# Two idle multiplications instead of eighteen during the norms of an eight-stage kernel

## The chip, the cores and the metric

The kernel runs on 8 cores of one Trainium2 chip, in two dies of four cores. Core c has batch c of the input and all the weights, and no core waits for another. A time is the device time of the slowest core in microseconds (us), from start to end of one execution. Each core has TensorE (PE; its weight loads are listed as PEld), VectorE (DVE), ScalarE (ACT), GpSimd (POOL) and SyncE (SP), which here only issues DMAs. Each engine works through its own list of instructions in order, and waits at semaphores for the others.

## The reference, cut to what matters

Eight blocks with the same frame around each, on 512 tokens of width 128 per core:

```python
def _layernorm(x, axis=-1, eps=1e-05):
    m = jnp.mean(x, axis=axis, keepdims=True)
    v = jnp.var(x, axis=axis, keepdims=True)
    return (x - m) / jnp.sqrt(v + eps)
...
x = x + _layernorm(_L0_attn_ref(_layernorm(x, axis=-1), ...), axis=-1)
x = x + _layernorm(_L0_ffn_ref(_layernorm(x, axis=-1), ...), axis=-1)
...
x = x + _layernorm(_L3_ffn_ref(_layernorm(x, axis=-1), ...), axis=-1)
```

The blocks are l0attn (gated attention with a small state space part and a feed-forward), l0ffn (six layers of windowed attention and feed-forward), l1attn (attention), l1ffn (two layers of windowed attention and feed-forward), l2attn (a selective state space block with a convolution), l2ffn (a mixture of eight experts), l3attn (linear attention with decay) and l3ffn (a feed-forward quantised to four bits). The multiplications that this case is about compute nothing of it: no result of theirs is read.

## The kernel before, in words

The 512 tokens lie in four tiles of 128 partitions. Each block is a stage with a function of its own (`stage_l0_attn`, `local_layers` for l0ffn and l1ffn, and so on). Between two stages stands `stage_norms` (lines 216 to 292): VectorE takes statistics of the last stage's result y tile by tile (L235, L239), ScalarE the deviation (L230), VectorE normalises (L248) and adds to x (L253), and then the same once more for the next stage's input, which becomes the new y (the last L248). The first of them, norms_first, has the second half alone, the last one the first half alone. The order on every engine is that of the program text, written by hand: all stages' parts one after the other. SyncE fetches the weights of later stages when the place they go to is free.

During `stage_norms` TensorE has no real work. It waits for the statistics of the first tile and then multiplies a tile of ones by the identity:

```python
            eng.wait_ge(*V.at(passes[0], "stats", 0))
            for _ in range(KEEP_AWAKE):
                nc.tensor.matmul(C.ps[:, 0, 0:P], C.ident[:, :], C.ones[:, :], start=True, stop=True)
```

This is line 288, at eight places (norms_first, and the norms after each stage but the last). The same constant governs a ninth place, in `stage_l2_attn`, between the input projections (L1940) and the products that wait for xcT (L1950):

```python
        for _ in range(KEEP_AWAKE):
            nc.tensor.matmul(ps[:, 0, 0:P], C.ident[:, :], C.ones[:, :], start=True, stop=True)
        eng.wait_ge(*A.at("xcT", 1))
```

In these stages ScalarE copies the projections to xi (L1824), VectorE convolves them (L1864, L1867), and ScalarE makes xcT of that (L1830).

What follows each place on TensorE: in l0attn, l1attn, l2attn, l2ffn and l3attn four transposes of the normalised tiles (`pe_turn`, L200) into one bank, which ScalarE copies to hT or y0T, and then the projections (L574, L1679 and L1680, L1940, L2171, L2362). In l0ffn and l1ffn TensorE first waits for GpSimd's preparations (L785 to L810) and then transposes (L1309) and projects (L1315). In l3ffn it transposes weights (L2499, L2503), and later the quantised input (L200).

Of the kernel before, what the change touches and what calls it, by code (L numbers as in the profile page):

```python
# [215 lines left out]
def stage_norms(nc, C, plan, name, before, add=True, then=True, twice=False):  # L216
# [64 lines left out]
    def pe(eng):  # L281


        if then:
            eng.wait_ge(C.filled, FILLS)
# [3 lines that stand above are left out]
# [4 lines left out]


FILLS = 7
KEEP_AWAKE = 18


def fill_constants(nc, C):
# [1466 lines left out]
def stage_l2_attn(nc, C, plan, start):  # L1766
# [167 lines left out]
    def pe(eng):  # L1934
# [7 lines left out]

        for _ in range(KEEP_AWAKE):
            nc.tensor.matmul(ps[:, 0, 0:P], C.ident[:, :], C.ones[:, :], start=True, stop=True)
# [801 lines left out]
```

## Time and profile before

| what | value |
|---|---|
| runs: median (lowest to highest) | 1177.72 us (1176.48 to 1178.95), n = 2 |
| the profiled execution | 1175.26 us |
| its span on the slowest core, core 2 | 1173.5 us |
| spans of all cores | 1156.4 to 1173.5 us |
| granted TensorE clock, cores 2 and 3 | 0.887 and 0.889 |
| granted TensorE clock, the other cores | 0.906 to 0.907 |
| busy on core 2: PE, DVE, ACT, POOL | 81%, 70%, 55%, 40% |

Times of rows count from the start of the core's span. The busy share of an engine is an average over stages that have different limits. The granted clock is the share of full speed that TensorE was allowed: 1.00 is 2.4 GHz and 0.50 is 1.2 GHz. Each fp32 product shows as two passes, so that the 18 multiplications of a place are 36 in the rows. A busy TensorE in the trace is not one at its peak, and a row that merges several instructions gives their start and the time they cover.

### The profile page before, as it was taken

To read this page: it belongs to the slowest core of one execution; us is meant where nothing else is said; L and a number is where in the kernel's file an instruction comes from. 1 tells how busy PE (TensorE), PEld (TensorE's weight loads), DVE (VectorE), ACT (ScalarE), POOL (GpSimd) and SP (SyncE) were. 2 spreads that over 40 slices of the span, in tenths; PEclk is the share of its full clock that TensorE was granted. 3 is DMA by queue.
4 is the path that set the end of the run, shared out by engine and by line. 5 is a ranking of instruction groups with operands and counts; after the bars stand their busy time and mean duration, and the time that the engine had idled before them with its cause. 6 is when DMAs were issued, how large, how long until landed. Compare 5 with 4: busy or idle time off the path is not lost. (4 is left out here: it accounts for less than half of the span.)

```text
span 1173.5 us, 21014 instructions; the slowest of 8 cores (1156.4 to 1173.5 us)
## 1 busy us (share of the span) xinstructions
PE 951.4 (81%) x8296; PEld 730.1 (62%) x8313; DVE 825.8 (70%) x1702; ACT 645.3 (55%) x1367; POOL 474.1 (40%) x353
## 2 busy tenths in 40 slices
PE   6896659999999999999998798488778858778643
PEld 5675447687778777776776455367666646546532
DVE  3565378888889888878883564577733786488866
ACT  2542348978888897889776333377745302121131
POOL 2343144666646746656552000454401426276000
PEclk8899779999999999999998789689978767778975
DMA  7000110020020110110000401100013000000000
GB/s 234 2 1 1 41 56 1 2 94 1 2 94 2 57 39 1 58 38 2 2 1 1 155 1 30 40 1 2 1 37 122 0 1 20 1 0 1 1 0 9
DMA packets 4608, 33.84 MB, mean 29 GB/s; under 512 B 416, under 2 KB 1440, under 8 KB 2080
## 3 DMA queue, kind: packets, MB, share of 16 engines
q1 hardware_dynamic: 4512, 32.51, 8.4%
q8 instruction: 67, 1.10, 0.4%
q14 instruction: 29, 0.24, 0.1%
HBM read 32.25 MB, written 0.26 MB: 28 GB/s over the span
## 5 line engine op out<-in xcount | busy, mean ns | idle before, releaser
L1315 PE MATMUL ps<-l0ffn_wqkv_upper,l0ffn_hT 128*96 128x512 f32 (+1 forms) x384 | 133.5, 429 | 22.8 <-ACT l0ffn_pr L911 14.5
L815 POOL TENSOR_TENSOR l0ffn_rq<-l0ffn_rq,l0ffn_r 128x1024 f32<-128x1024 f32 x48 | 115.2, 2400 | 61.4 <-DVE l0ffn_r L1118 61.4
L911 ACT ACTIVATE l0ffn_pr<-ps,l0ffn_negmax,l0ffn_rn 128x96 f32<-128x96 f32 x384 | 126.3, 467 | 14.3 <-DVE l0ffn_negmax L1134 13.9
L828 POOL TENSOR_TENSOR l0ffn_pr<-l0ffn_pr,l0ffn_rec 128x768 f32<-128x768 f32 x48 | 70.6, 1470 | 135.7 <-DVE l0ffn_rec L1143 135.7
L1315 PEld LDWEIGHTS ps<-l0ffn_wqkv_upper,l0ffn_hT 128*96 128x96 f32 (+1 forms) x384 | 60.9, 181 | 44.8 <-ACT l0ffn_pr L911 24.8
L1315 PE MATMUL ps<-l0ffn_wqkv_lower,l0ffn_hT 128*128 128x512 f32 (+1 forms) x192 | 77.0, 401 | 0.0
L1114 DVE TENSOR_TENSOR l0ffn_rq<-ps,l0ffn_tables_scaled 128x1024 f32<-128x1024 f32 x48 | 58.6, 1221 | 21.1 <-ACT l0ffn_squares L890 18.5
L1149 DVE COPY l0ffn_va<-ps 96x512 f32<-96x512 f32 x96 | 63.0, 676 | 10.6 <-PE ps L1315 10.1
L1375 PE MATMUL ps<-ident,l0ffn_pr 128*96 128x128 f32 x384 | 52.5, 281 | 18.8 <-ACT l0ffn_aoT L925 18.8
L288 PE MATMUL ps<-ones,ident 128*128 128x128 f32 x288 | 43.1, 321 | 24.4 <-DVE bn_st L235 24.4
L957 ACT ACT_TABLE_LOAD x48 | 61.6, 1283 | 0.8
L1100 DVE TENSOR_REDUCE l0ffn_n_or_least<-l0ffn_squares 128x16 f32<-128x1024 f32 x48 | 58.1, 1211 | 5.1 <-ACT l0ffn_squares L890 5.1
L1118 DVE TENSOR_TENSOR l0ffn_r<-ps,l0ffn_tables_scaled 128x512 f32<-128x512 f32 x96 | 61.3, 680 | 0.0
L1375 PEld LDWEIGHTS ps<-ident,l0ffn_pr 128*96 128x96 f32 x384 | 42.8, 129 | 28.6 <-ACT l0ffn_aoT L925 23.8
L890 ACT ACTIVATE l0ffn_squares<-ps 128x512 f32<-128x512 f32 x96 | 51.8, 591 | 11.9 <-PE ps L1315 8.1
L288 PEld LDWEIGHTS ps<-ones,ident 128*128 128x128 f32 x288 | 41.7, 235 | 25.7 <-issue 25.7
L918 ACT ACTIVATE l0ffn_pT<-ps 96x1024 f32<-96x1024 f32 x48 | 49.2, 1026 | 14.6 <-PE ps L1375 14.6
L230 ACT ACTIVATE bn_ve<-bn_mv,eps 128x4 f32<-128x4 f32 x16 | 4.8, 297 | 94.4 <-DVE bn_mv L239 94.4
L1131 DVE TENSOR_REDUCE l0ffn_negative<-ps 128x8 f32<-128x768 f32 x48 | 45.8, 954 | 14.4 <-PE ps L1365 13.2
L1388 PEld LDWEIGHTS ps<-l0ffn_pT,l0ffn_va 96*64 96x64 f32 x1536 | 48.7, 140 | 11.3 <-ACT l0ffn_pr L911 4.6
L459 POOL TENSOR_TENSOR l0attn_pr<-l0attn_pr,l0attn_rec 128x512 f32<-128x512 f32 x32 | 33.3, 1040 | 55.4 <-DVE l0attn_rec L542 55.2
L1343 PE MATMUL ps<-ident,l0ffn_rq 128*128 128x128 f32 x384 | 49.0, 276 | 7.8 <-POOL l0ffn_rq L815 6.9
(472 smaller groups left out, 2573.4 us busy)
## 6 DMA issues: line engine op xcount, KB each, us to landing
weights<-in_l0ffn_qkv SPq DMA_DIRECT2D x6, 1600.0 KB, 8.1
weights<-in_l0ffn_rest SPq DMA_DIRECT2D x6, 1049.0 KB, 6.5
weights<-in_l2ffn SPq DMA_DIRECT2D x1, 2288.0 KB, 11.0
weights<-in_l3attn SPq DMA_DIRECT2D x1, 2209.0 KB, 17.1
weights<-in_l2attn SPq DMA_DIRECT2D x1, 1990.0 KB, 10.0
weights<-in_l0attn SPq DMA_DIRECT2D x1, 1712.0 KB, 10.3
weights<-in_l1ffn_qkv SPq DMA_DIRECT2D x2, 832.0 KB, 10.6
weights<-in_l1ffn_rest SPq DMA_DIRECT2D x2, 793.0 KB, 12.8
```

Of the source, the lines that this page charges most:

```text
L288: nc.tensor.matmul(C.ps[:, 0, 0:P], C.ident[:, :], C.ones[:, :], start=True, stop=True)
L815: nc.gpsimd.tensor_tensor(rq[:, u], rq[:, u], r2[:, u % 2], ALU.add).then_inc(*G(i, "rot", u))
L828: nc.gpsimd.tensor_tensor(pr[:, n % 4], pr[:, n % 4], rec[:, n % 4, :].unsqueeze(2).to_broadcast([P, 8, NK]), ALU.mult).then_inc(*G(i, "pr ...
L890: nc.scalar.activation(sq[:, u % 2, hf * 512:(hf + 1) * 512], C.bank(bank["qk"][u] + hf), ACT.Square).then_inc(*A(i, "sq", u, hf))
L911: nc.scalar.activation(pr[:, n % 4, h, :], score(n)[:, h // 4, h % 4, :], ACT.Exp, bias=nm[:, n, h:h + 1], scale=over_query(n)[:, h // 4, ...
L957: nc.scalar.activation(early[:, k:k + 1], C.ones[:, 0:1], function).then_inc(*A(i, "early", k))
L1100: nc.vector.tensor_reduce(n2_or_least[:, x, :, 0], sq[:, x, :].rearrange("p (h e) -> p h e", h=H), AX, ALU.add).then_inc(*V(i, "n2sum", u))
L1114: nc.vector.tensor_tensor(dst, banks, cs.unsqueeze(1).to_broadcast([P, H, E]), ALU.mult).then_inc(*V(i, "cos", u))
L1118: last = nc.vector.tensor_tensor(dst[:, :, a:a + E // 2], banks[:, :, b:b + E // 2], sn[:, a:a + E // 2].unsqueeze(1).to_broadcast([P, H, ...
L1149: nc.vector.tensor_copy(va[0:NK, j, hf * 512:(hf + 1) * 512], C.bank(bank["V"][m], NK)).then_inc(*V(i, "va", m))
L1315: product = nc.tensor.matmul(out, hT[:, part, at:at + n], w[:, col:col + 512], start=(k == 0), stop=(k == 2))
L1375: product = nc.tensor.transpose(ps[0:NK, bank["pT"][n] + h // 4, h % 4 * P:(h % 4 + 1) * P], pr[:, n % 4, h, :], C.ident[:, :])
```

## The change

One constant:

```diff
-KEEP_AWAKE = 18
+KEEP_AWAKE = 2
```

No instruction changes its place. On TensorE each of the nine places has 2 multiplications of ones instead of 18; the lists of the other four engines are the same. The first of the two places shown is TensorE's list at the norms before l2attn and in l2attn's beginning. In these rows, 128x512 and the like are the shapes of the results, and x4 counts the products.

```order
 L1428 MATMUL ps<-l1ffn_hnT,weights 128x256 x2
 L1440 MATMUL ps<-weights,l1ffn_hid 128x128 x6
-L288 MATMUL ps<-ones,ident 128x128 x18
+L288 MATMUL ps<-ones,ident 128x128 x2
 L200 MATMUL ps<-ident,y 128x128 x4
 L1940 MATMUL ps<-l2attn_y0T,weights 128x512 x4
-L1944 MATMUL ps<-ones,ident 128x128 x18
+L1944 MATMUL ps<-ones,ident 128x128 x2
 L1950 MATMUL ps<-weights,l2attn_xcT 128x256 x2
 L1951 MATMUL ps<-weights,ident 128x256
```

Both bursts of this place shrink, the one in the norms and the one between the projections and the products of xcT. The second place is the end of l2attn and the norms before l2ffn.

```order
 L2031 MATMUL ps<-ident,l2attn_yt 128x128 x2
 L1997 MATMUL ps<-weights,l2attn_gT 128x128 x2
-L288 MATMUL ps<-ones,ident 128x128 x18
+L288 MATMUL ps<-ones,ident 128x128 x2
 L200 MATMUL ps<-ident,y 128x128 x4
 L2171 MATMUL ps<-l2ffn_hT,weights 128x512 x2
```

Here the transposes of y (L200) come right behind the ones, so that they start when both the ones are through and y is there.

## Rows read from the trace of the kernel before

**Rows 1.** The cores: us from first to last instruction, mean granted clock.

```profile
core 0: 1164.2 us, clock 0.906
core 2: 1173.5 us, clock 0.887
```

**Rows 2.** Lines 288 and 1944, core 2: durations in ns (min/median/max), first and last start.

```profile
L288 PE MATMUL ps<-ones,ident x288: 274/275/553, 4.5 to 1118.6; 128*128 128x128 f32 x144
L1944 PE MATMUL ps<-ones,ident x36: 273/308/308, 886.3 to 890.9; 128*128 128x128 f32 x36
```

**Rows 3.** Two pieces of the chain of waits, core 2: start us, us, what.

```profile
886.46 4.75 PE ps L1944 x36
...
971.51 6.86 PE ps L288 x36
```

**Rows 4.** Timeline of TensorE, core 2, norms_l0attn: start us, us, work, idle before.

```profile
129.89 4.26 PE L288 MATMUL ps<-ones,ident 128*128 128x128 f32 x36 [1.20 <-DVE bn_st L235]
140.67 0.66 PE L1309 MATMUL ps<-ident,y 128*128 128x128 f32 x2 [6.53 <-POOL l0ffn_hid L810]
```

**Rows 5.** Stretches of core 2: engines' busy us, then clock, DMA share, GB/s.

```profile
137.40:140.60 3.20, 0.00 (x0) 0.00 (x0) 0.00 (x0) 0.07 (x1) 3.13 (x8) 0.50 0.00 0
675.70:682.70 7.00, 6.57 (x25) 2.79 (x24) 4.86 (x11) 0.60 (x1) 0.00 (x0) 0.98 0.00 0
891.00:906.00 15.00, 15.00 (x64) 10.42 (x63) 2.71 (x5) 7.35 (x10) 0.00 (x0) 0.81 0.02 5
971.50:976.20 4.70, 4.69 (x22) 4.70 (x23) 4.02 (x24) 0.55 (x3) 0.00 (x0) 0.50 0.39 122
976.60:986.00 9.40, 8.65 (x42) 5.83 (x40) 3.79 (x12) 3.18 (x7) 6.78 (x5) 0.81 0.00 0
1027.30:1030.90 3.60, 3.59 (x17) 3.60 (x18) 3.20 (x19) 0.30 (x1) 0.00 (x0) 0.50 0.00 0
1031.50:1045.00 13.50, 12.15 (x39) 6.62 (x39) 10.43 (x23) 5.55 (x10) 11.35 (x27) 0.81 0.00 0
```

**Rows 6.** Timeline of TensorE, core 2, the beginning of l3ffn.

```profile
1119.29 0.83 PE L2499 MATMUL ps<-ident,weights 128*128 128x128 f32 x6 [0.41 <-DVE y L248]
...
1128.80 1.12 PE L200 MATMUL ps<-ident,l3ffn_xq 128*128 128x128 f32 x4 [8.35 <-DVE l3ffn_xq L393]
```

**Rows 7.** Timeline of TensorE, core 2, norms_l0ffn and the beginning of l1attn.

```profile
656.96 4.26 PE L288 MATMUL ps<-ones,ident 128*128 128x128 f32 x36 [0.93 <-DVE bn_st L235]
663.21 0.63 PE L200 MATMUL ps<-ident,y 128*128 128x128 f32 x4 [1.99 <-DVE y L248]
664.77 1.19 PE L1679 MATMUL ps<-l1attn_hT,weights 128*128 128x512 f32 x2 [0.93 <-ACT l1attn_hT L1610]
```

**Rows 8.** Timeline of TensorE, core 2, the first products of l0attn.

```profile
18.14 2.07 PE L574 MATMUL ps<-l0attn_hT,weights 128*128 128x512 f32 x2 [0.93 <-ACT l0attn_hT L467]
```

**Rows 9.** Timeline of TensorE, VectorE and ScalarE, core 2, the beginning of l2attn.

```profile
882.76 3.70 PE L1940 MATMUL ps<-l2attn_y0T,weights 128*128 128x512 f32 x8 [0.75 <-ACT l2attn_y0T L1820]
...
884.68 0.49 DVE L1864 TENSOR_SCALAR l2attn_cv<-l2attn_xi,weights 128x512 f32<-128x512 f32 x1 [3.44 <-ACT l2attn_xi L1824]
...
890.32 0.72 ACT L1830 ACTIVATE l2attn_xcT<-l2attn_cv,weights 128x512 f32<-128x512 f32 x1 [1.94 <-DVE l2attn_cv L1867]
```

**Rows 10.** Timeline of VectorE and TensorE, core 2, norms_l2attn into l2ffn.

```profile
976.50 1.11 DVE L248 TENSOR_SCALAR y<-x,bn_mv,bn_rs 128x128 f32<-128x128 f32 x4
...
978.19 0.70 PE L200 MATMUL ps<-ident,y 128*128 128x128 f32 x4
```

**Rows 11.** Timeline of ScalarE and VectorE, core 2, the beginning of l3attn.

```profile
1035.00 0.57 ACT L2278 ACTIVATE l3attn_hT<-ps 128x512 f32<-128x512 f32 x1
...
1037.01 0.69 DVE L2310 TENSOR_TENSOR l3attn_tm<-ps,weights 128x512 f32<-128x512 f32 x1 [1.19 <-PE ps L2362]
```

**Rows 12.** Stretches of core 0, columns as in group 5.

```profile
660.00:690.00 30.00, 26.30 (x85) 14.68 (x85) 16.43 (x38) 5.15 (x9) 2.14 (x4) 0.60 0.45 140
...
878.00:938.00 60.00, 47.55 (x270) 36.71 (x270) 37.84 (x69) 27.90 (x44) 21.39 (x13) 1.00 0.24 78
```

## The prediction

> **What bounds the kernel.** By the page's engine line TensorE is the busiest engine, but it pauses too, and the chain of waits passes from engine to engine: what a change is worth has to be read stage by stage. The view of the cores says whose stages count. The run ends with core 2, at 1173.5 us and a mean granted clock of 0.887; core 0 of the same die is done at 1164.2 us with 0.906 [rows 1]. The profiled execution took 1175.26 us, 1.76 us more than core 2's span. The sum below is made against it; the median of the runs shown, 1177.72 us, lies 2.46 us above.
>
> The multiplications of ones show as 288 passes of line 288 (eight norms, 36 each, since each fp32 product shows as two passes) and 36 of line 1944 in the middle of l2attn [rows 2]. The chain of waits holds two of the nine bursts, with 6.86 and 4.75 us [rows 3]. Read naively, that is 11.6 us to be had. But the chain names the work that ended last, and not how close behind it the next one stood. That is looked up at each place.
>
> **What the change removes.** Of the 36 passes at each place four stay; 288 go in all. Nothing is added, nothing is moved. So there are two prices: how long a burst holds up real work (a gain), and what TensorE's granted clock does if the engine idles instead (a loss). The loss is priced from rows of like work at either clock. 1.00 is 2.4 GHz and 0.50 is 1.2 GHz; long stretches of core 2 stand at 0.81, between the two.
>
> *Four places cost nothing.* After norms_l0attn the burst ends at 134.15, and the next product starts at 140.67, when TensorE has waited 6.53 us for GpSimd's preparations [rows 4] and the clock has already fallen to 0.50 [rows 5]. The norms ahead of the other local-attention stage, l1ffn, have the same pattern. The cover is that GpSimd work; without it the first pairs of products would be about 1 us slower at each place. At norms_first the engine waits for weights anyway. After norms_l3attn the first products transpose weights for which nobody waits, and the next that count start at 1128.80, after 8.35 us of idling, at 1.12 us for four transposes [rows 6]. This is the price of four transposes at the low clock.
>
> *norms_l0ffn, ahead of l1attn.* Four transposes take 0.63 us here and the first two projections 1.19 us, mostly at full clock. With four passes left, the engine idles from about 657.5 to 663.2 [rows 7], nearly as long as ahead of the two low stretches above. I take the clock as fallen: 1.12 − 0.63 = 0.49 us for the transposes; and 2.07 us, what the first two 512-column products of l0attn took at the low clock [rows 8], − 1.19 = 0.88 us. ScalarE and VectorE wait for both. **+1.37 us.** At the most the delay also costs the high stretch from 675.7 to 682.7, with 6.57 us of products [rows 5]: 6.6 us more. At the least nothing, if the clock holds.
>
> *norms_l1ffn, ahead of l2attn.* Again 0.49 for the transposes. Of the eight passes of projections (3.70 us, so 0.93 a pair) only the first pair stands on the path: VectorE's convolution waits for ScalarE's copy of it, and the others hide behind the convolution, which runs from 884.68 until ScalarE takes its last part at 890.32 [rows 9]. 2.07 − 0.93 = 1.14. **+1.63 us**; at the least nothing.
>
> *The burst of line 1944.* By the chain it ends at 891.21, and xcT, for which the next products wait, at 890.32 + 0.72 = 891.04 [rows 3, 9]: it holds up 0.17 us at most. Behind it lie 15 us in which TensorE is busy without a gap at 0.81 [rows 5]. Without the burst the engine idles for up to 4 us there, less if the projections run slower. If the clock falls, the first part of the 15 us runs at 0.50. How long a part, I take from the two dense bursts that began at the low clock and saw it rise: 4.7 us (from 971.5) and 3.6 us (from 1027.3) [rows 5]. A microsecond at 0.50 does the work of 0.62 us at 0.81, a loss of 0.38. 4.7 × 0.38 = **+1.8 us**, with the longer of the two, as the cautious choice where nothing else tells them apart; at the least −0.17, at the most double.
>
> *norms_l2attn, ahead of l2ffn.* This burst ran at 0.50 itself and does hold up work: y is complete at 976.50 + 1.11 = 977.61, the transposes start at 978.19 [rows 10]. That gives 0.58 us, and 0.42 goes back as they take 1.12 instead of 0.70. But the clock rose during the burst, and the next 9.4 us ran at 0.81 with TensorE busy for 8.65 of them [rows 5]. Now this work has to run until the clock rises: the mean of 4.7 and 3.6 is 4.1 us, × 0.38 = 1.6. **+1.4 us**; −0.58 at the least.
>
> *norms_l2ffn, ahead of l3attn.* The same clock [rows 5], but the transposes are hidden: ScalarE comes to the copy of hT only at 1035.00, behind a table load and two small operations. VectorE then waits 1.19 us for the first projections, so their speed counts [rows 11]: **+1.6 us**; nothing at the least.
>
> The sum is 1.37 + 1.63 + 1.8 + 1.4 + 1.6 = 7.8 us. 1175.26 + 7.8 = **1183 us**, 0.7% more. All lowest values together give −0.75, 1174.5 us. The highest are 7.8, the lost stretch of 6.6 and the last three terms doubled (4.8): 19.2, or 1194.5 us.
>
> **Rivals.** *The 0.81 goes, and the kernel is faster.* Core 2 holds 0.81 from 891 to 906, where core 0 is at 1.00 [rows 5, 12], and it ends 9.3 us later [rows 1]. The eight passes ahead of line 1944 still took 0.46 us each, so the level came down between them and 891: in the burst. If the burst is the straw that brings it, core 2 will run as core 0 does: 1164.2 + 1.76 = 1166, and on it the losses. At full clock a low microsecond costs 0.5, so with the shorter stretch of 3.6 us for l2ffn and l3attn, no fall at line 1944 and the 0.6 us gained, they are 1.37 + 1.63 + 3.6 − 0.6 = 6: 1172 us. It decides once 9.3 us exceed the losses. For it speaks the place of the onset; against it that the projections stay, and that core 0 ran the same burst and kept 1.00. Chance 0.2. The Trainium skill (TensorE: Matmul & The Clock Gate, Part 1, "Seeing it yourself") tells of a current limit that brings a whole die to a clock between the two levels, and says that operands of all ones do not trip it. By that rule the 0.81 stays, and the time is 1183. Core 0, of the same die, was spared [rows 12], so the trace does not bear out the whole die; what ones do, no row shows.
>
> *The clock holds.* If four passes are enough, only the hold-ups of 0.58 and 0.17 us go: 1174.5 us. For it: not every pause in the rows is followed by a fall, the 2 us between the burst and the transposes ahead of l1attn were not [rows 7]. Against: the new gaps are two to three times that. Chance 0.1. The same page, "Why this matters for your kernels", warns of idle gaps between bursts of products, because the engine then drops to the half clock. By that rule this rival falls away and the sum stays; the trace agrees for 137.4 to 140.6, 0.50 after a pause [rows 5].
>
> *More is lost than the first products.* Every delay also shifts what is later done at which clock. If the high stretch at 675.7 is lost, it is 1183 + 6.6 = 1190 us. For it: core 0, at the same place in the program, had a mean of only 0.60 from 660 to 690 [rows 12]. Against: the shift of 1.4 us is a fifth of that stretch. Chance 0.16.
>
> *The bursts are on the path, as the chain has them.* Then 11.6 us go: 1163.7 us. Against: y and xcT were there 0.76 and 0.17 us before the bursts ended [rows 3, 9, 10]. Chance 0.02.
>
> **Numbers.** The forecast, 1179 to 1187, gets 0.52. The range 1171 to 1192 takes in the first rival's 1172, the second and most of the third, and leaves out the far ends. Two per cent, about what a measurement of this kernel can tell from no change, is 23.6 us; all the cases lie inside. Faster by that 0.01, within 0.97, slower 0.02.
>
> **What would show it.** In the changed kernel: four passes at each place; transposes of about 1.1 us ahead of l1attn, l2attn and l2ffn; the first projections of l1attn and l2attn at about 1 us a pass; 0.50 in the first microseconds behind xcT, of l2ffn and of l3attn; both local-attention stages as before. It is wrong if these stretches show 1.00, if no core shows 0.81 any more, or if a stage without a named step changes by over 2 us.

## The result and the profile after

The changed kernel took 1170.24 us in the median of 28 executions, against 1178.93 us for the kernel before in the same series: a ratio of 0.9934, with a 95% interval from 0.9921 to 0.9948. By the mark of two per cent it is no difference; by the interval it is 0.7% faster. The forecast was 1183 us, 0.7% slower, with a range from 1171: wrong in its sign, and the median lies 0.8 us below the range. (Executions in which a whole die was disturbed are left out of the ratios, and those above 1210 us out of the counts of pairs below, but not out of the medians.)

The first view is again that of the cores. These are three rows of the changed kernel; its profiled execution took 1171.14 us.

```profile
core 0: 1162.8 us, clock 0.893
core 1: 1169.4 us, clock 0.889
core 2: 1164.5 us, clock 0.893
```

Against [rows 1]: core 2 is 9 us faster though its mean clock rose by no more than 0.006, and the slowest core is now another, core 1. All eight clocks lie between 0.889 and 0.893, so no pair of cores stands apart any more. The next rows are the stretches of core 2 that answer to [rows 5] (columns as there).

```profile
676.00:690.00 14.00, 13.29 (x59) 6.99 (x58) 9.58 (x21) 4.66 (x9) 0.00 (x0) 0.88 0.00 1
882.00:886.00 4.00, 3.25 (x6) 1.34 (x5) 0.02 (x1) 1.20 (x2) 2.47 (x5) 0.50 0.98 315
891.00:906.00 15.00, 12.99 (x64) 9.10 (x64) 3.14 (x6) 8.13 (x11) 0.00 (x0) 1.00 0.02 6
971.50:976.20 4.70, 2.00 (x5) 1.21 (x6) 2.54 (x9) 1.93 (x4) 1.52 (x2) 0.50 0.00 0
```

The third row is the result in one line: the 15 us from 891 ran at 1.00 where they had run at 0.81. The second is the price: the projections just before ran at 0.50, with the DMA share at 0.98. Here is TensorE's timeline of the changed kernel, core 2, at the five places that I had priced (columns as in [rows 4]).

```profile
656.98 0.68 PE L288 MATMUL ps<-ones,ident 128*128 128x128 f32 x4 [0.93 <-DVE bn_st L235]
663.23 1.08 PE L200 MATMUL ps<-ident,y 128*128 128x128 f32 x4 [5.56 <-DVE y L248]
665.24 2.08 PE L1679 MATMUL ps<-l1attn_hT,weights 128*128 128x512 f32 x2 [0.93 <-ACT l1attn_hT L1610]
...
881.27 1.09 PE L200 MATMUL ps<-ident,y 128*128 128x128 f32 x4 [5.57 <-DVE y L248]
883.11 5.85 PE L1940 MATMUL ps<-l2attn_y0T,weights 128*128 128x512 f32 x8 [0.75 <-ACT l2attn_y0T L1820]
888.80 0.61 PE L1944 MATMUL ps<-ones,ident 128*128 128x128 f32 x4
892.40 1.13 PE L1950 MATMUL ps<-weights,l2attn_xcT 128*128 128x256 f32 x4 [2.99 <-ACT l2attn_xcT L1830]
...
973.46 1.09 PE L200 MATMUL ps<-ident,y 128*128 128x128 f32 x4 [5.05 <-DVE y L248]
975.29 3.78 PE L2171 MATMUL ps<-l2ffn_hT,weights 128*128 128x512 f32 x4 [0.75 <-ACT l2ffn_hT L2075]
...
1024.11 1.09 PE L200 MATMUL ps<-ident,y 128*128 128x128 f32 x4 [5.05 <-DVE y L248]
1026.18 6.00 PE L2362 MATMUL ps<-l3attn_hT,weights 128*128 128x512 f32 x8 [0.99 <-ACT l3attn_hT L2278]
```

After 5.0 to 5.6 us of idling the four transposes take 1.08 to 1.09 us instead of 0.63 to 0.72, and the projections behind them run at the low clock too. The slow products that I forecast are there. What I did not forecast as the likeliest is that the 0.81 would go, and what I did not foresee at all is in the table: the time from one stage's first pass of ones to the next's, in us, over the cores.

| stage | before, cores without 0.81 | before, core 2 | after, all cores |
|---|---|---|---|
| l0ffn | 526.8 to 528.3 | 527.1 | 526.9 to 528.8 |
| l1attn | 76.7 on four, 74.0 and 75.1 on two | 72.4 | 72.1 to 72.2 on five, 73.9 to 74.1 on three |
| l1ffn | 144.7 on four, 143.4 and 146.0 on two | 145.8 | 145.9 to 146.0 |
| l2attn | 89.6 to 90.0 | 96.4 | 92.2 |
| l2ffn | 48.1 | 55.8 | 50.7 |
| l3attn | 85.4 to 85.6, once 88.7 | 85.8 | 87.6 to 88.7 |

So there are two accounts. A core that runs into the 0.81 loses 6.4 us in l2attn and 7.7 us in l2ffn, 14 us in all; the change takes that away. And against the cores that had no 0.81, every core now takes 2.2 us more in l2attn, 2.6 in l2ffn and about 2.2 in l3attn; there the change costs. In l1attn four of the eight cores gain 2.6 to 4.6.

### The profile page after: what moved, and what is told of

The parts are those of the page before. It is cut to its first block and busy times, and to the rows that moved or that the text cites. A ratio compares the mean times of both kernels' runs of the same rounds, so it can differ in the third digit from the quotient of the medians.

```text
span 1169.4 us, 20455 instructions; the slowest of 8 cores (1162.8 to 1169.4 us)
## 1 busy us (share of the span) xinstructions
PE 910.0 (78%) x8025; PEld 684.9 (59%) x8025; DVE 824.0 (70%) x1702; ACT 646.7 (55%) x1367; POOL 473.4 (40%) x353
## 5 line engine op out<-in xcount | busy, mean ns | idle before, releaser
L918 ACT ACTIVATE l0ffn_pT<-ps 96x1024 f32<-96x1024 f32 x48 | 49.3, 1026 | 14.4 <-PE ps L1375 14.4
L1141 DVE TENSOR_REDUCE l0ffn_sm<-l0ffn_pr 128x8 f32<-128x768 f32 x48 | 44.9, 936 | 13.9 <-ACT l0ffn_pr L911 13.5
L1388 PE MATMUL ps<-l0ffn_pT,l0ffn_va 96*64 96x64 f32 x1536 | 53.7, 226 | 0.0
```

The source lines that it names most:

```text
L1388: product = nc.tensor.matmul(ps[r:r + 64, bank["O"][n], o:o + BQ], va[0:NK, 2 * t + b, v:v + E], pT[0:NK, n % 2, h % 2 * 4 + h // 2, b * B ...
```

## The experiments

The kernel before is compared on the same chip in each series. KEEP_AWAKE stays one number; where the edit reads `KEEP = {...}`, the places named have a number of their own. Two theories stood against each other. **Theory A**: the burst of line 1944 is what brings the 0.81, as the prediction's first rival had it. **Theory B**: the burst of norms_l1ffn keeps the clock at 1.00 for the eight projections of l2attn, and these, dense and at full clock while the weights of l2ffn and l3attn stream in, bring it. The burst of line 1944 would then only follow.

The last column counts how often a pair of cores (0 and 1, 2 and 3, 4 and 5, 6 and 7) ran a whole execution with a mean clock at least 0.011 below the highest of that kernel's cores, wherever in the program it lost it. On the chip of the first series the pair 4 and 5 had 0.81 at other places with every kernel, so it is left out there.

| kernel | median us | ratio to before (95%) | pairs low |
|---|---|---|---|
| the change | 1170.24 | 0.9934 [0.9921, 0.9948] | 0 of 104 |
| *series 1: before* | 1186.77 | | 58 of 81 |
| e1: line 1944 alone at 2 | 1186.81 | 1.0022 [0.9974, 1.0069] | 13 of 27 |
| e2: norms_l1ffn alone at 2 | 1180.92 | 0.9973 [0.9933, 1.0013] | 2 of 30 |
| e3: all norms at 2, line 1944 at 18 | 1183.97 | 0.9957 [0.9892, 1.0022] | 0 of 27 |
| e4: the change, three norms at 18 | 1183.24 | 0.9968 [0.9895, 1.0041] | 3 of 27 |
| *series 2: before* | 1187.44 | | 25 of 40 |
| e5: the change again | 1182.74 | 0.9896 [0.9803, 0.9990] | 3 of 12 |
| e6: all at 18, loads later | 1167.94 | 0.9874 [0.9766, 0.9982] | 2 of 16 |
| e7: norms_l0ffn alone at 2 | 1177.20 | 0.9969 [0.9906, 1.0032] | 24 of 40 |
| e8: e6 and e7 together | 1163.36 | 0.9834 [0.9776, 0.9893] | 0 of 16 |
| *series 3: before* | 1177.87 | | 37 of 92 |
| e9: the change, loads later | 1170.10 | 0.9969 [0.9925, 1.0013] | 0 of 36 |
| e10: only norms_l1ffn and line 1944 at 18 | 1178.89 | 1.0022 [0.9992, 1.0052] | 16 of 40 |
| e11: e6 again | 1163.66 | 0.9908 [0.9867, 0.9948] | 4 of 40 |

### e1: line 1944 alone

```diff
-KEEP_AWAKE = 18
+KEEP_AWAKE, KEEP = 18, {'before_xcT': 2}
-        for _ in range(KEEP_AWAKE):
+        for _ in range(KEEP["before_xcT"]):
```

> Only the burst of line 1944 shrinks from 18 to 2; the eight norms keep 18. Theory A (that burst brings the 0.81 level, and its loss is the whole gain): no core shows 0.81 in l2attn, l2ffn and l3attn, l2attn takes about 90 us and l2ffn about 48 on every core, and the time is about 1167 us, below the changed kernel, as nothing else is lost. Theory B (the burst of norms_l1ffn brings it, by keeping the clock at 1.00 for the eight projections while weights stream in): 0.81 stays on two cores or more, l2attn about 96 and l2ffn about 56 there, and the time is about 1178 us. Theory C (the gain comes from l1attn, 76.7 us on most cores before and 72.1 after): l1attn stays at about 76 here and the time is 1178 us.

Measured: 1186.81 us, no difference. TensorE's timeline of e1, core 2, and a stretch of the same core:

```profile
889.88 0.61 PE L1944 MATMUL ps<-ones,ident 128*128 128x128 f32 x4
894.68 2.07 PE L1950 MATMUL ps<-weights,l2attn_xcT 128*128 128x256 f32 x4 [4.19 <-ACT l2attn_xcT L1830]
896.54 1.06 PE L1951 MATMUL ps<-weights,ident 128*128 128x256 f32 x2
897.39 1.51 PE L1950 MATMUL ps<-weights,l2attn_xcT 128*128 128x256 f32 x4
```

```profile
898.00:906.00 8.00, 8.00 (x25) 4.64 (x24) 0.00 (x0) 3.93 (x5) 0.00 (x0) 0.81 0.00 1
```

Cores 2 and 3 have the 0.81 without the burst. It comes less often (13 of 27 pairs against 58 of 81), so the burst may have a part in it, which nine executions do not settle; but it is not the straw: Theory A falls. The rows show something else as well. With the burst of the norms whole, the projections are done early, TensorE idles for 4.19 us, and the first products of xcT then run at the low clock: 2.07 us for four passes, against 1.13 at 1.00. Cores without 0.81 take 92.4 us for l2attn in e1, 2.4 more than before. This is the term of +1.8 that I had for this gap.

### e2 and e3: the projections at the low clock

```diff
-KEEP_AWAKE = 18
+KEEP_AWAKE, KEEP = 18, {'before_xcT': 18, 'norms_l1ffn': 2}
```

> Only the burst of norms_l1ffn shrinks to 2; line 1944 and the other norms keep 18. Theory A: 0.81 stays, and the time is 1178 us plus up to 1.6 for the slower first projections of l2attn, about 1179. Theory B: 0.81 goes, l2ffn takes 48 us on every core and the time is about 1167 + 1.6 = 1169 us. Theory C: 1178 us with l1attn at 76 us on most cores.

```diff
-KEEP_AWAKE = 18
+KEEP_AWAKE, KEEP = 2, {'before_xcT': 18}
```

> All eight norms have 2, line 1944 keeps 18: the change without its ninth place. Theory A: 0.81 comes back on two cores or more, and the time is the changed kernel's 1170 us plus the 6 + 8 us that the level cost in l2attn and l2ffn, less what was idle there, about 1180 us. Theory B: no 0.81, and 1170 us as for the whole change. Theory C: no 0.81 is needed; 1170 us, l1attn at 72 us.

Measured: in both, the pairs but (4, 5) are rid of the 0.81, in 55 of 57 cases. The medians don't show it, since cores 4 and 5 of this chip set the end: in e2's profile they ran at 0.81 from 644 to 803 and from 1044 to 1149, in e3's from 151 to 309. Executions of e2 and e3 in which every pair was spared took 1171.9 and 1172.1, and 1169.5, 1169.8 and 1172.1 us. First two stretches of e2's core 2, then its TensorE timeline on core 0:

```profile
882.00:886.00 4.00, 1.09 (x4) 0.72 (x4) 1.94 (x10) 0.63 (x2) 1.60 (x5) 0.50 1.04 343
898.00:906.00 8.00, 8.00 (x34) 4.74 (x33) 0.00 (x0) 5.07 (x6) 0.00 (x0) 1.00 0.00 1
```

```profile
885.05 5.91 PE L1940 MATMUL ps<-l2attn_y0T,weights 128*128 128x512 f32 x8 [0.75 <-ACT l2attn_y0T L1820]
890.80 4.18 PE L1944 MATMUL ps<-ones,ident 128*128 128x128 f32 x36
894.82 1.03 PE L1950 MATMUL ps<-weights,l2attn_xcT 128*128 128x256 f32 x4
```

The burst of line 1944 is whole (36 passes), the weights stream (share 1.04), and there is no 0.81; the eight passes of projections took 5.91 us instead of 3.70. Theory B holds as to the burst of norms_l1ffn. Whether the fast projections bring the level or that burst itself, no run separates. For the projections speaks the onset: on core 2 of e1 it lies at 891.0, 8 us after the end of that burst (882.98) and 1 us after that of the projections (890.04).

### e4: only the bursts that I had priced as useful

```diff
-KEEP_AWAKE = 18
+KEEP_AWAKE, KEEP = 2, {'before_xcT': 2, 'norms_l1attn': 18, 'norms_l2attn': 18, 'norms_l2ffn': 18}
```

> The change with 18 kept at norms_l1attn, norms_l2attn and norms_l2ffn, 2 at the five other norms and at line 1944. Theory A and B alike: no 0.81; l1ffn, l2ffn and l3attn go back to 144.7, 48.1 and 85.5 us from 146.0, 50.7 and 87.7, l1attn stays at 72 us: about 1170.2 - 1.3 - 2.6 - 2.2 = 1164 us. If bursts at the later norms bring the level by themselves, 0.81 shows in l2ffn or l3attn and the time is 1170 us or more.

Measured: 1183.24 us, set by cores 4 and 5; the two fastest executions took 1170.7 and 1171.3 us. That is no gain over the change, a miss. TensorE on core 0, from norms_l2attn on:

```profile
966.48 6.92 PE L288 MATMUL ps<-ones,ident 128*128 128x128 f32 x36 [1.21 <-DVE bn_st L235]
973.23 0.60 PE L200 MATMUL ps<-ident,y 128*128 128x128 f32 x4
974.58 1.98 PE L2171 MATMUL ps<-l2ffn_hT,weights 128*128 128x512 f32 x4 [0.75 <-ACT l2ffn_hT L2075]
```

The burst does its local work: the four passes of L2171 take 1.98 us against 3.78 in the change. Yet l2ffn as a whole took 51.7 us on six cores, against 50.7 in the change and 48.1 before. On cores 4 and 5 of the same execution, which came to it 9 to 16 us later, the same instructions took 48.1. So a burst's worth does not lie in the products right behind it alone: the rest of the stage runs at other clocks (a mean of 0.86 on core 0 and 0.93 on core 4), and which, no row of before told.

### e5 to e8: the other half of Theory B, and l1attn

e5 is the change once more, as a control on this chip.

> The changed kernel once more, as the control on the chip of this series, where cores 4 and 5 show 0.81 in most executions of every kernel run so far. Theory A (line 1944 alone) and theory B (norms_l1ffn, the clock at 1.00 for the eight projections while weights stream in) alike: cores 0 to 3, 6 and 7 show no 0.81 and end at 1163 to 1170 us; where cores 4 and 5 are spared too, the time is 1170 us, else about 1184. Theory R (0.81 comes by chance, whatever the kernel): cores 0 to 3, 6 and 7 of this kernel show a mean clock under 0.887 as often as those of the kernel before, in about two of three executions.

Measured: two spared executions of 1170.4 and 1171.1 us, as at first; its profiled execution (slowest core 1192.6 us) had 0.81 at other places (cores 6 and 7 from 25 to 300, cores 0 and 1 from 645 to 804, cores 4 and 5 from 1032). At such places other kernels have it too (from 644 on in e2, e4 and e6), as Theory R would have it; at 886 to 891, behind the projections of l2attn, neither profile of the change shows it.

e6 leaves all bursts and moves the loads: the weights of l2ffn and l3attn are fetched once a point in the middle of l2attn is reached, so that they stream from about 922 to 935 (e11, core 2) instead of 876 to 891 (before, core 2).

```diff
-         + [("l2attn", "l1attn"), ("l2ffn", "l1ffn"), ("l3attn", "l1ffn"), ("l3ffn", "l2attn")])
+         + [("l2attn", "l1attn"), ("l2ffn", "l2attn_mid"), ("l3attn", "l2attn_mid"), ("l3ffn", "l2attn")])
...
-    C.ends["l2attn"] = V.at("y")
+    C.ends["l2attn"], C.ends["l2attn_mid"] = V.at("y"), V.at("yt", 0)
```

> All bursts of 18 as before, but the two weight loads of l2ffn and l3attn, which streamed in at about 876 to 892 us, wait until the first chunk of l2attn is done (about 926 us). Theory B: with no weights streaming in during the projections, 0.81 no longer begins there; cores 0 to 3, 6 and 7 stay at 1155 to 1165 us in most executions, l2attn takes 90 and l2ffn 48 us, and where cores 4 and 5 are spared the time is about 1166 us. Theory A: the burst of line 1944 still brings it, and two of three executions of the other pairs end at 1174 to 1178 us. Theory R: the same as A.

Measured: 1167.94 us from four executions between 1163.0 and 1177.4 us, ratio 0.9874. In the profiled execution no core has the 0.81 at 890; cores 2 and 3 have it from 644 to 804. Where the low pair of the execution of 1177.4 us had it, no trace shows. Core 2, two stretches:

```profile
700.00:740.00 40.00, 36.51 (x187) 18.51 (x185) 13.00 (x34) 13.17 (x23) 0.00 (x0) 0.75 0.00 0
891.00:906.00 15.00, 11.63 (x64) 8.79 (x64) 7.06 (x16) 5.96 (x10) 3.29 (x7) 1.00 0.00 0
```

The transfer is the other half: with every burst whole, moving it alone is enough. e11 below is the same kernel on more executions.

e7 cuts the burst of norms_l0ffn alone, e8 does that and moves the loads.

```diff
-KEEP_AWAKE = 18
+KEEP_AWAKE, KEEP = 18, {'before_xcT': 18, 'norms_l0ffn': 2}
```

> Only the burst of norms_l0ffn shrinks to 2. Theory C (in l1attn the short burst is a gain): l1attn takes 72 to 74 us on every core instead of 76.7 on most, l1ffn 146 instead of 144.7, and what follows is as before: spared cores end about 3 us earlier than in the kernel before, at 1152 to 1162 us; disturbed pairs 0.81 as often as before under theory B and A. The rival: the shift of the later stages against the clock takes the 3 us back in l2attn, l2ffn or l3attn, and spared cores end at 1155 to 1165 us as before.

> The later loads and the short burst of norms_l0ffn together, all other bursts 18. Theories B and C: no 0.81 on cores 0 to 3, 6 and 7, l1attn 72 to 74, l1ffn 146, l2attn 90, l2ffn 48, l3attn 85.5 us: these cores end at 1153 to 1163 us, and where cores 4 and 5 are spared the time is about 1163 us, under both kernels. Theory A: 1174 to 1178 us on two of three of the other pairs. If the bursts' worth hangs on when they fall, l2attn or l2ffn come out 2 to 3 us longer and the gain is lost.

Measured: l1attn takes 72.0 to 72.2 or 74.0 us on every core of both, as in the change, so its gain comes from this burst. l1ffn takes 145.8 to 146.0. e7's total is not told apart from before (0.9969 [0.9906, 1.0032]), so Theory C holds for the stage and not for the gain of the change. In e7's profile all eight cores ran at 0.81, from 886 to 889 on until 1046 to 1049; core 1's row stands for them:

```profile
891.00:906.00 15.00, 15.00 (x64) 10.33 (x63) 3.10 (x6) 7.31 (x9) 0.00 (x0) 0.81 0.00 1
```

e8's profile has none of it there, and e8 takes 1163.36 us, 0.9834 [0.9776, 0.9893] of before: it beats both kernels, with one constant for one place and one order of loads.

### e9 to e11: the two accounts apart

e9 is the change with the later loads, e11 is e6 again, and e10 has 18 at norms_l1ffn and line 1944 alone, with the loads where they were.

> The change (2 everywhere) with the loads of l2ffn and l3attn moved behind l2attn's first chunk: the price of the missing bursts alone, with no 0.81 on either side. Theory B: stages as in the changed kernel (l1attn 72 to 74, l1ffn 146, l2attn 92.2, l2ffn 50.7, l3attn 87.7 us), spared executions at 1167 to 1170 us, so 3 to 6 us above the kernel before with the same later loads (1163 to 1164 us where spared). The rival: the later loads shorten something in the changed kernel too (the projections, or the stages that the DMA crosses), and it comes out at 1163 us, no slower.

```diff
-KEEP_AWAKE = 18
+KEEP_AWAKE, KEEP = 2, {'before_xcT': 18, 'norms_l1ffn': 18}
```

> The change with 18 kept at two places only, norms_l1ffn and line 1944, that is, on either side of l2attn's projections; loads as before. Theory B: these two are enough to have the projections at full clock with the weights streaming in, and 0.81 comes back from about 890 us in at least half of the pairs of cores, l2attn 96 and l2ffn about 56 us there, the time about 1178 us or more. The rival: it also takes the bursts of other norms (through when the clock rises), 0.81 stays away, l2attn takes 90 us, and the time is about 1168 us.

> The kernel before with the later loads once more, beside the change with later loads on one chip. Theory B: spared executions at 1163 to 1164 us, 3 to 6 us under that kernel; 0.81 from 890 us on no pair.

Measured: e11 1163.66 us, e9 1170.10 us, e10 1178.89 us. First the cores 0 to 2 of e10; then a stretch of its cores 0 and 2 in turn; then two of e11's core 2.

```profile
core 0: 1173.0 us, clock 0.882
core 1: 1174.2 us, clock 0.880
core 2: 1161.8 us, clock 0.897
```

```profile
884.00:889.00 5.00, 5.00 (x38) 4.64 (x36) 4.24 (x7) 3.05 (x5) 0.00 (x0) 0.89 0.96 325
891.00:906.00 15.00, 14.31 (x64) 9.85 (x63) 4.55 (x8) 8.69 (x11) 0.71 (x1) 0.81 0.01 2
...
884.00:889.00 5.00, 4.38 (x36) 4.11 (x35) 3.17 (x5) 2.09 (x4) 0.00 (x0) 1.00 0.06 25
891.00:906.00 15.00, 13.05 (x72) 9.08 (x70) 4.72 (x8) 11.22 (x15) 2.79 (x1) 1.00 0.01 2
```

```profile
885.00:891.00 6.00, 5.38 (x40) 4.98 (x39) 3.13 (x5) 2.05 (x4) 0.00 (x0) 1.00 0.00 0
891.00:906.00 15.00, 13.26 (x73) 9.37 (x71) 4.72 (x8) 10.39 (x14) 2.79 (x1) 1.00 0.01 2
```

With these two bursts put back, the level comes back: sixteen of forty pairs are low, and on core 0 the clock falls while its transfer still runs (share 0.96). On core 2 of the same execution the transfer was over by then (0.06), and it stays at 1.00. That one pair fits Theory B; it does not decide which pair falls. In the kernel before core 0 ran its projections from 885.87 at full clock beside the transfer (share 1.03 from 886 to 888, 1.10 from 888 to 890), core 1 was still loading at 888 to 890 (0.88), and both kept 1.00. So the two conditions together bring the level often, not always. In e10's spared cores l2attn takes 89.9 us, as before: its 2.2 us hang on these two bursts. Their l2ffn takes 50.5 us, as in the change, and their l3attn 90.3, which is worse than with any other kernel: here too a stage's time depends on when it begins.

e9 against e11 is the price of the missing bursts with the 0.81 absent from both profiled executions, but for 3 us around 1127 in e11's: 1170.10 − 1163.66 = 6.4 us. e9 takes what the change takes: moving the loads gains nothing where the projections run at 0.50 anyway. And the executions of before in series 3 that ran lowest, 1163.4 to 1164.0 us (three of 25), take what e11 takes; 1177.87 − 1163.5 = 14.4 us is the price of the level once more, next to the 14 from the stages.

## Why the prediction was wrong, step by step

**The step that failed is the base of the sum.** I added the losses to 1175.26 us, the time of an execution whose slowest core lost 14 us to the 0.81 in l2attn and l2ffn, and gave the case that it goes a chance of 0.2. "Against it that the projections stay", I wrote. They did stay, but at 0.50 instead of 1.00, by my own step for l2attn (transposes and the first pair slowed by the missing burst): I priced the delay and did not ask what a slower engine would no longer trigger. Nor did I look at the DMA share beside the projections, though the onset lay in the end of that transfer. Two stretches of core 2 in the kernel before show both:

```profile
882.00:886.00 4.00, 3.25 (x9) 1.57 (x9) 1.24 (x3) 2.40 (x4) 2.58 (x5) 1.00 1.02 333
886.70:890.00 3.30, 3.30 (x27) 3.30 (x27) 3.16 (x6) 1.68 (x3) 0.00 (x0) 0.81 0.88 305
```

The rival named line 1944 as the straw, and e1 shows that this was the wrong burst; its time of 1172 us was near, in part by errors that cancel, below.

The Trainium skill (TensorE: Matmul & The Clock Gate, Part 1, "Seeing it yourself") says that operands of all ones do not trip the limit that gives 13/16 of full speed, and that it takes the whole die. The runs agree with the first as far as they go (here one operand is ones, the other the identity): e3 has the ones of line 1944 whole and no 0.81 at cores 0 to 3. My inference from it, that the 0.81 would therefore stay, was wrong: the ones of norms_l1ffn also keep the clock up for the projections, and without them the level stayed away (e2). With the second the runs differ: cores 0 and 1 of e10 fell while 2 and 3 of the same die did not.

**The four places at no cost: right.** The cover named for norms_l0attn holds. In TensorE's timeline of the changed kernel, core 2, the next product starts at 140.69, with 10.10 us of idling instead of 6.53:

```profile
140.69 0.66 PE L1309 MATMUL ps<-ident,y 128*128 128x128 f32 x2 [10.10 <-POOL l0ffn_hid L810]
```

l0ffn keeps its 527.1 us, and the time from the last burst to the end is 59.0 us in e9 and 59.1 in e11 (core 0). l1ffn is up to 1.3 us longer on the cores that gain in l1attn, but so it is in e4 and e7, which keep the burst of norms_l1attn whole: it does not come from that burst. By which products it is longer, was not looked into.

**l1attn, +1.37 forecast, −0.3 measured on core 2, for which I had worked it out, and −2.6 to −4.6 on the four cores with 76.7.** The local price was right: 1.08 us for the transposes (0.45 more, forecast 0.49) and 2.08 for the first pair (0.89 more, forecast 0.88). But the stage got shorter, since the clock rises earlier in it. The same stretch of core 0, in the kernel before and in the change:

```profile
676.00:690.00 14.00, 14.00 (x48) 8.22 (x48) 7.33 (x15) 1.90 (x4) 0.00 (x0) 0.52 0.00 1
```

```profile
676.00:690.00 14.00, 13.29 (x58) 6.67 (x56) 10.97 (x24) 4.43 (x8) 0.00 (x0) 0.88 0.00 1
```

I had [rows 12] in hand, 0.60 for core 0 from 660 to 690, and read it as a danger, that the high stretch might be lost (the third rival). On the four cores with 76.7 it could only be won. e7 shows the gain by that burst alone.

**l2attn, +1.63 and +1.8 forecast, +2.2 measured.** The first term stands: VectorE, in the changed kernel on core 2, waits 4.85 us for the first projections instead of 3.44, 1.41 more.

```profile
885.98 0.49 DVE L1864 TENSOR_SCALAR l2attn_cv<-l2attn_xi,weights 128x512 f32<-128x512 f32 x1 [4.85 <-ACT l2attn_xi L1824]
```

The second did not occur in the change: the first four passes behind xcT took 1.13 us, at 1.00. The terms were not independent: e2, which shortens the first burst alone, and e1, which shortens the second alone, both take 92.4 us on cores without 0.81, and the change, which shortens both, 92.2. The gap at line 1944 is 4.19 us if the projections run fast (e1) and 2.99 if they run slowly, and the clock held through the shorter one. I wrote that the gap would be "less if the projections run slower" and did not draw the consequence. The remaining 0.8 us arise later in the stage and were not followed up.

**l2ffn, +1.4 forecast, +2.6 measured; l3attn, +1.6 forecast, 2.2 or more measured.** The slow products are there: L2171's four passes take 3.78 us at the low clock and 1.98 at the high one, a difference of 1.8 us by itself. But the rise of the stages is not shown to come from the bursts that I put it down to. e1 and e2 keep the burst of norms_l2attn whole, and their l2ffn takes 51.6 us on cores without 0.81, 3.5 more than before and 0.9 more than in the change. Here is the whole stage in the kernel before (core 0), in e1 (core 4) and in the change (core 0) in turn:

```profile
968.20:1016.30 48.10, 38.92 (x229) 29.99 (x229) 30.66 (x108) 11.17 (x19) 25.84 (x17) 0.93 0.04 13
...
967.90:1019.50 51.60, 40.97 (x228) 32.01 (x229) 33.21 (x108) 11.17 (x19) 25.53 (x17) 0.86 0.04 12
...
965.50:1016.20 50.70, 36.48 (x197) 26.01 (x197) 31.12 (x108) 11.17 (x19) 25.51 (x17) 0.84 0.04 12
```

With the same 36 passes of ones ahead of it, e1's stage has a mean clock of 0.86 instead of 0.93. l3attn, with its burst whole, takes 86.9 us on most of these cores, 1.5 more than before. So most of both rises is there already in runs whose bursts at these two places are whole and whose l2attn is 2.4 us longer; how the clock depends on that was not tried.

**The sum.** By the stages, core 0 in e9 against e11: −4.5 (l1attn) + 1.2 (l1ffn) + 2.2 + 2.6 + 2.1 = +3.6 us. Between the medians it is 6.4: in e9's profile the last cores are 5 and 7, 5 us behind core 0, with 528.5 and 528.7 us in l0ffn and 73.9 to 74.1 in l1attn, while in e11 the last core is 0.6 us behind core 0. Against 7.8 forecast that looks close, but a wrong sign in l1attn and a term that did not occur stand against two that measured more and are not shown to come from their bursts: it is not a confirmation. Nor is the price a sum over places: from l2attn's first ones to the end, core 4 takes 282.6 us before and 289.8 in e1, with one burst short, and core 0 takes 289.5 in the change, with nine. The account of the change is then −14 for the level, +6 for the bursts: about −8, as measured (1170.24 − 1178.93 = −8.7).

**The rivals.** That the clock holds (1174.5) and that the bursts are on the path (1163.7) fell: the transposes behind the gaps take 1.08 or 1.09 us, and without its bursts the kernel takes 6.4 us more, not 11.6 less, where the 0.81 is absent on both sides (e9 against e11).

## What to carry to other kernels

Before a sum is made against a profiled execution, ask whether its slowest core has a clock that the others have not, and make the sum on both; a change that slows one burst of products can lift a lower clock that this burst brought on. Look at what streams beside a dense stretch: here a transfer moved by some 40 us was worth 14 us, more than all nine bursts, and the two kernels that have it with all bursts whole, or all but one (e11, 1163.66 us, and e8, 1163.36 us), were the fastest. And keep terms apart only where none changes the gap that another rests on, or the time at which a later stage begins.

## What the runs showed of the hardware that was not expected

- The level of 0.81 took pairs of cores (0 and 1, 2 and 3, 4 and 5, 6 and 7), one pair in some executions and all four in e7's. Where it began behind the projections of l2attn, it did so 0.1 to 2.7 us after their end on all 14 cores of four profiles (before, e1, e7, e10), and it lasted about 160 us, with 0.50 in TensorE's longer pauses, long after the transfer was over: 886.6 to 1046.3 on core 2 before, 891.0 to 1050.5 on core 2 of e1. At other places it lasted as long: 643.5 to 803.3 on core 4 of e2, 150.8 to 309.5 on core 4 of e3; once, in e5, 276 us. Those that began at 1032 or later had 0.50 behind them from 1134 to 1149 on, until the end.
- It came at those other places (25 to 300, 151 to 309, 644 to 804, 1032 to 1149) more on some chips than on others, whatever the number of ones. No run here tells why, nor which pair falls.
- An idle stretch made a stage faster: with 5.56 us of idling ahead of l1attn the clock of core 0 from 676 to 690 was 0.88, with the ones 0.52. It is not the ones alone: cores 2 and 3 took 72.4 and 71.7 us with them, too. How the pause does that was not tried.
- The same instructions of l2ffn, with the same burst ahead of them, took 48.1 us on cores 4 and 5 of e4 and 51.7 on its other cores, which began the stage 9 to 16 us earlier.
